# Joining the experts, the second cross attention and the feed-forward of a two-layer block into one program, combining expert results by tile pairs, and reordering the start of the first cross attention

## The edit

- Experts, second cross attention and feed-forward become one block without barriers between them. Buffers that used to be freed by the end of a block are carved out of each other's room, and waits on semaphores say when they are free. The ring of first-norm results of the feed-forward has 8 slots in place of 12.
- The expert results are read back by eight pairs (tile n of both batches) in place of four chunks, and each pair is added to X inside the turns of the second cross attention: pair 0 before turn 0, pairs 1 to 4 in turns 0 to 3, pairs 5 to 7 in turn 4. The inverse roots are made on GpSimd by power, pair by pair.
- Weights of the second cross attention are loaded during self attention, and its key and value blocks are made in the preparation of the experts.
- The first norm of the feed-forward, for its first four pairs, is done by VectorE in the draining turns 17 to 19 of the second cross attention. TensorE goes on to the feed-forward after the last tile of the cross attention is added.
- The first cross attention loads keys before values and X in four parts, takes statistics of eight tiles before its first turn and of the other eight in turn 1, and makes inverse roots on GpSimd instead of a square root on ScalarE.

```diff
-            pe.wait_ge(kv_in, 16 * KV_LOADS)
-
-            for w, bank0 in ((wk, 0), (wv, 1)):
-                for r in range(R):
-                    for k, rows in enumerate((P, C2)):
+            for w, bank0, arrived, loads in ((wk, 0, k_in, K_LOADS), (wv, 1, v_in, V_LOADS)):
+                pe.wait_ge(arrived, 16 * loads)
+                for k, rows in enumerate((P, C2)):
+                    for r in range(R):
                         mm = pe.matmul(ps_s[:, bank0, r // 2, (r % 2) * pair:(r % 2 + 1) * pair],
                                        w[0:rows, k, r * P:(r + 1) * P], ctx_sb[0:rows, k, :],
-                                       start=k == 0, stop=k == 1)
+                                       start=k == 0 and r % 2 == 0, stop=k == 1 and r % 2 == 1)
                 mm.then_inc(prep_pe, 1)
 
-            pe.wait_ge(w_in, 16 * LOADS)
+            pe.wait_ge(w_in, 16)
...
-                    pe.wait_ge(prep_dve, 1)
-                    pe.wait_ge(prep_dve, 2)
+                    if n < 2:
+                        pe.wait_ge(prep_dve, n + 1)
                     if n >= 2:
                         pe.wait_ge(prep_act, n - 1)
...
+            def statistics(n, quarters):
+
+                for q in quarters:
+                    dve.wait_ge(x_in[q], 16)
+                    for t in range(q * QUARTER, (q + 1) * QUARTER):
+                        dve.bn_stats(stats[:, t, :], X[:, t, :]).then_inc(s_stats, 1)
+                dve.wait_ge(s_stats, (n + 1) * 2 * QUARTER)
+                for q in quarters:
+                    for t in range(q * QUARTER, (q + 1) * QUARTER):
+                        dve.bn_aggr(mv[:, t, :], stats[:, t, :]).then_inc(s_aggr, 1)
+
+            statistics(0, FIRST_TILES)
+            dve.wait_ge(s_aggr, 2 * QUARTER)
+            dve.wait_ge(s_rstd, 2)
             for s in (normed, maxed, shifted, summed, inverted, added):
...
+                if is_turn(i, 1):
+                    statistics(1, LATER_TILES)
+                if is_turn(i, 5):
+                    dve.wait_ge(s_aggr, TILES)
+                    dve.wait_ge(s_rstd, 4)
                 if live(i - 5):
...
+            def inverse_roots(n, quarters):
+
+                pool.wait_ge(s_aggr, (n + 1) * 2 * QUARTER)
+                for q in quarters:
+                    pool.tensor_scalar(quarter(root, q), quarter(mv, q)[:, :, 1], EPS, None, ALU.add).then_inc(s_var, 1)
+                pool.wait_ge(s_var, 2 * n + 2)
+                for q in quarters:
+                    pool.tensor_tensor(quarter(rstd, q), quarter(root, q), quarter(minus_half, q), ALU.pow).then_inc(s_rstd, 1)
+
+            inverse_roots(0, FIRST_TILES)
...
+    def products(self, pe, C, keys, values):
+
+        pe.wait_ge(C.w_in, 16 * C.loads)
+        for to, w in ((keys, C.wk), (values, C.wv)):
+            for k, rows in enumerate((P, C2)):
+                for g in range(GROUPS1):
+                    mm = pe.matmul(to[:, g * BATCH * CTX:(g + 1) * BATCH * CTX], w[0:rows, k, g * P:(g + 1) * P], C.ctx[0:rows, k, :],
+                                   start=k == 0 and g == 0, stop=k == 1 and g == GROUPS1 - 1)
+            mm.then_inc(self.made, 1)
+
+    def build(self, dve, C, keys, values):
+
+        for n, (dst, made, bias) in enumerate(((self.kblk, keys, C.bk), (self.vT, values, C.bv))):
+            dve.wait_ge(self.made, n + 1)
+            for b in range(BATCH):
+                for g in range(GROUPS1):
+                    at = (g * BATCH + b) * CTX
+                    dve.scalar_tensor_tensor(
+                        out=dst[:, b, g, :].rearrange("p (h j) -> p h j", h=GH),
+                        in0=made[:, at:at + CTX].unsqueeze(1).to_broadcast([P, GH, CTX]),
+                        scalar=bias[:, g:g + 1], in1=C.mask[:, :].unsqueeze(2).to_broadcast([P, GH, CTX]),
...
+            sp.wait_ge(mla_in, 2 * c + 2)
+            sp.dma_start(mlad[c * CHUNK:(c + 1) * CHUNK, :].rearrange("(t p) d -> p t d", p=P),
+                         mla[:, c * CT:(c + 1) * CT, :]).then_inc(mla_out, 16)
+        sp.wait_ge(K.in_place, BATCH * GROUPS1)
...
+        mm.then_inc(folded, 1)
+
+        K.products(pe, C, keys, values)
+
...
+        K.turn(pe, 0, keys, values, ident)
+        for t in range(PROJECTED_FIRST):
+            project(t)
+        K.turn(pe, 1, keys, values, ident)
+        K.turn(pe, 2, keys, values, ident)
...
+        dve.wait_ge(folded, 1)
+        dve.tensor_tensor(rbb[:, :], ps_y[1][:, 0:EXPERTS], R.rb[:, :], ALU.add).then_inc(owr_in, 1)
+        K.build(dve, C, keys, values)
+        dve.wait_ge(num_in, 16 * CHUNKS)
+        dve.wait_ge(den_in, 16 * CHUNKS)
...
+    def combined_at(i):
+
+        return (i + 1,) if i < HEAD - 2 else range(HEAD - 1, PAIRS) if i == HEAD - 2 else ()
+
+    def sync(sp):
+        sp.wait_ge(H.out_made, SLOT_TILES)
+        prefetch(sp, F)
...
+        def combine(pair):
+
+            tiles = tuple(pair + TILES_PER_BATCH * b for b in range(BATCH))
+            dve.wait_ge(H.Y_in[pair], 16)
+            for n, done in enumerate((firsts, combined)):
+                for b, x in enumerate(tiles):
+                    if n:
+                        dve.wait_ge(firsts, 2 * pair + b + 1)
+                    dve.scalar_tensor_tensor(out=X[:, x, :], in0=Y[:, n, x, :], scalar=H.weight[:, n, x:x + 1], in1=X[:, x, :],
+                                             op0=ALU.mult, op1=ALU.add).then_inc(done, 1)
+            for b, x in enumerate(tiles):
+                dve.wait_ge(combined, 2 * pair + b + 1)
+                dve.bn_stats(stats[:, x, :], X[:, x, :]).then_inc(s_stats, 1)
+            for b, x in enumerate(tiles):
+                dve.wait_ge(s_stats, 2 * pair + b + 1)
+                dve.bn_aggr(mv[:, x, :], stats[:, x, :]).then_inc(s_aggr, 1)
+
+        dve.wait_ge(Q.step, 6)
+        combine(0)
+        dve.wait_ge(s_aggr, 2)
+        for s in (normed, *maxed, *shifted, *summed, *inverted, added):
+            dve.sem_inc(s, LEAD)
...
+                if isinstance(i, int):
+                    dve.wait_ge(s_rstd, min(i // 2 + 1, PAIRS))
+                    if i == HEAD - 1:
+                        dve.wait_ge(s_rstd, PAIRS)
+                x = tile_of(t, par)
+                dve.tensor_scalar(xn[:, par, :], X[:, x, :], mv[:, x, 0:1], rstd[:, bass.ds(x, 1)],
+                                  ALU.subtract, ALU.mult).then_inc(normed, 1)
+            if isinstance(i, int) and i < HEAD:
+                for pair in combined_at(i):
+                    combine(pair)
+            if live(i - 2):
+                t, s = i - 2, par
+                for g in range(GROUPS1):
...
+        def inverse_root(pair):
+
+            c = slice(pair, TILES, TILES_PER_BATCH)
+            pool.wait_ge(s_aggr, 2 * pair + 2)
+            pool.tensor_scalar(root[:, c], mv[:, c, 1], EPS, None, ALU.add).then_inc(s_var, 1)
+            pool.wait_ge(s_var, pair + 1)
+            pool.tensor_tensor(rstd[:, c], root[:, c], minus_half[:, :], ALU.pow).then_inc(s_rstd, 1)
+
...
+    EARLY = {1: (0,), 2: (1, 2), 3: (3,)}
+    EARLY_PAIRS = sum(len(p) for p in EARLY.values())
...
+        for g in range(GROUPS1):
+            pe.wait_ge(shifted[g], has(TILES - 1))
+            pe.wait_ge(pT_in[g], has(TILES - 1))
+        pe.wait_ge(qT_in, has(TILES - 1))
+        pe.wait_ge(cross_added, has(TILES - 1))
...
+    def early(dve, turn):
+
+        if turn == 0:
+            dve.wait_ge(W.v_in, 16 * W.vloads)
+            for n in range(EARLY_PAIRS):
+                aggregate(dve, n)
+        for n in EARLY.get(turn, ()):
+            first_norm(dve, n)
+
...
+        rooms = Rooms(m, R, Q)
+        K, H = CrossBlocks(Scope(nc, ctx, "xak"), rooms), Handover(Scope(nc, ctx, "hand"))
+        F = FfnWeights(Scope(nc, ctx, "ffnw"), rooms.of_w2)
+        moe = experts(m, X, rooms, R, Q, C, K, H, load_ternary, ident, aon, aod, ard, mlad, yd, w2)
+        S = Scope(nc, ctx, "xa1")
+        xa1, ended = cross(S, X, stats, rooms, C, Q, K, H, F, load_feed, lambda dve, turn: early(dve, turn), ident)
+        ffn, early = feed_forward(Scope(nc, ctx, "ffn"), X, stats, rooms, Q, F, H, ended, ident, identb, out)
 
+        @block.vector
+        def _(dve):
+            moe.vector(dve)
+            xa1.vector(dve)
+            ffn.vector(dve)
 
         @block.gpsimd
...
-            phase_xattn1(nc, X, stats, C, F,
-                         lambda sp: F.load(sp, a["fb1"], a["fb2"], a["g1"], a["n1"], a["g2"], a["n2"]), ident)
-            phase_ffn(nc, X, stats, Q, F, ident, identb, out)
+                    def ahead(sp, turn):
+                        R.load(sp, turn, a["ow"], a["ob"], a["rw"], a["rb"], a["b1"], a["b2"], a["w1"])
+                        if turn == 2:
+                            C.load_keys(sp, a["ctxT"], a["Wk1"], a["Wv1"], a["bk1"], a["bv1"], a["mask8"])
+                        if turn == 3:
+                            C.load_queries(sp, a["Wq1"], a["Wo1"], a["bq1"], a["bo1"])
+
```

(132 more changed lines are left out.)

1725 lines of the change are left out of this document (809 added, 916 removed).

## The computation

```python
x = x + _L0_xattn_ref(_layernorm(x), ctx_768, Wq, Wk, Wv, Wo, bo)        # 8 heads of 64, softmax over 77
x = x + _L0_ffn_ref(_layernorm(x), ...)
#   self attention over 1024 tokens, 16 heads with K and V of 8; output projection;
#   router: softmax over 8 experts, top 2, weights divided by their sum; every expert is
#   gelu(x @ w1 + b1) @ w2 + b2 (256 -> 512 -> 256); out = x + 0.3 * weighted sum
x = x + _L1_xattn_ref(_layernorm(x), ctx_768, Wq, bq, Wkv, bkv, Wo, bo)  # 16 heads of 16, softmax over 77
x = x + _L1_ffn_ref(_layernorm(x), ln1_g, ln1_b, w1, b1, ln2_g, ln2_b, w2, b2)
#   h = layernorm(x) * g + b; rows rounded to 8 bits, w1 to three values; h = gelu(h @ w1 + b1)
#   h = layernorm(h) * g2 + b2; rounded the same way; h @ w2 + b2      (256 -> 1024 -> 256)
```

## The kernel as it stood

| what | value |
|---|---|
| median of three runs | 1023.96 us |
| the profiled execution, its own time | 1027.26 us |
| span of the profile | 1025.4 us |
| granted TensorE clock, mean | 0.889 |
| TensorE matmul busy | 821.2 us (80%) |
| VectorE busy | 694.3 us (68%) |
| ScalarE busy | 576.4 us (56%) |
| GpSimd busy | 257.4 us (25%) |
| DMA | 52.37 MB, mean 51 GB/s |

### Profiler output for the unedited kernel

How to read it: one execution, slowest core, us unless ns; L and a number is a source line. 1 busy time by engine, 2 the same in 40 slices (tenths; PEclk the granted TensorE clock), 3 DMA queues, 4 the chain that set the end, 5 groups by cost and what they waited for, 6 DMA issues and landing times. The chain is left out here.

```text
span 1025.4 us, 17898 instructions
## 1 busy us (share of the span) xinstructions
PE 821.2 (80%) x6131; PEld 439.7 (43%) x6131; DVE 694.3 (68%) x1070; ACT 576.4 (56%) x1227; POOL 257.4 (25%) x331
## 2 busy tenths in 40 slices
PE   6899875589999999999836699999707788738774
PEld 4678643012222222222234366666505666513443
DVE  4478555999999999998027122432275999668895
ACT  0433222079999999999901245444203566429794
POOL 6144241000000000000000344554201744333331
PEclk9999978579999999999956799999955899966898
DMA  6000002100001010051165422122152000000000
GB/s 184 1 0 0 1 31 96 59 25 28 20 28 31 20 32 28 22 136 46 48 193 183 139 65 66 63 68 62 37 164 77 4 1 0 1 0 0 21 32 31
DMA packets 42315, 52.37 MB, mean 51 GB/s; under 512 B 7528, under 2 KB 33384, under 8 KB 42112
## 3 DMA queue, kind: packets, MB, share of 16 engines
q1 hardware_dynamic: 38496, 41.17, 13.2%
q0 software_dynamic: 3744, 10.23, 3.2%
HBM read 37.37 MB, written 13.76 MB: 50 GB/s over the span
## 5 line engine op out<-in xcount | busy, mean ns | idle before, releaser
L825 DVE TENSOR_REDUCE att_mh<-att_ps_m 128x2 f32<-128x1024 f32 x256 | 294.9, 1218 | 16.3 <-PE att_ps_m L753 16.1
L879 ACT ACTIVATE att_e<-att_ps_s 128x512 f32<-128x512 f32 x512 | 277.1, 596 | 19.4 <-PE att_ps_s L772 11.3
L788 PE MATMUL att_ps_o<-att_e,attn_v 128*32 128x256 f32 x2048 | 163.6, 392 | 6.6 <-ACT att_o L867 6.6
L753 PE MATMUL att_ps_m<-attn_k,attn_q 48*128 48x512 bf16 x512 | 104.5, 405 | 23.2 <-DVE att_mh L825 11.7
L772 PE MATMUL att_ps_s<-attn_q,attn_k 51*128 51x512 bf16 x512 | 101.3, 392 | 9.0 <-ACT att_e L879 8.0
L788 PEld LDWEIGHTS att_ps_o<-att_e,attn_v 128*32 128x32 f32 x2048 | 41.2, 108 | 111.2 <-issue 54.6
L1208 ACT ACTIVATE moe_mla<-moe_ps_g,rw_b 128x128 f32<-128x128 f32 x156 | 44.6, 369 | 76.9 <-PE moe_ps_g L1148 75.5
L1139 PE MATMUL moe_ps_h<-rw_w,moe_mla 128*128 x156 | 76.1, 611 | 0.3 <-issue 0.3
L836 POOL CAST att_mp<-att_mf 128x16 bf16<-128x16 f32 x16 | 3.1, 197 | 288.2 <-DVE att_mf L818 288.2
L1158 PE MATMUL moe_ps_y<-moe_w,moe_mla 128*128 x312 | 74.0, 380 | 1.3 <-ACT moe_mla L1208 1.3
L772 PEld LDWEIGHTS att_ps_s<-attn_q,attn_k 51*128 51x128 bf16 x512 | 25.0, 93 | 116.5 <-ACT att_e L879 109.7
(11 more groups left out here) (267 smaller groups left out, 1424.2 us busy)
## 6 DMA issues: line engine op xcount, KB each, us to landing
rw_w<-w_dram SPq DMA_DIRECT2D x8, 512.0 KB, 4.2
moe_w<-w_dram SPq DMA_DIRECT2D x8, 512.0 KB
rw_w<-moe_results SPq DMA_DIRECT2D x8, 512.0 KB, 7.5
qk_parts<-qkv_part SPq DMA_DIRECT2D x8, 384.0 KB, 3.2
X<-x_dram SPq DMA_DIRECT2D x1, 2048.0 KB, 11.4
moe_rows<-moe_mla SPq DMA_DIRECT2D x4, 512.0 KB, 2.9
out_dram<-X SPq DMA_DIRECT2D x8, 256.0 KB, 2.1
attn_q<-qk_parts SPq DMA_DIRECT2D x32, 48.0 KB
```

The costliest lines, as they stand in the source:

```text
L753: mm = pe.matmul(ps_m[:, i % 2, side, :], q[rows, s, c, t * P:(t + 1) * P], k[rows, g, c, half * 512:(half + 1) * 512], start=True, stop=True)
L788: mm = pe.matmul(ps_o[32 * j:32 * (j + 1), at], v[:, s // 2 % SLOTS, w, j, :], e[:, u % E_SLOTS, j, at], start=w == part == 0, stop=w == U ...
L825: dve.tensor_reduce(mh[:, s % 2, half, :, c, t], ps_m[:, i % 2, :, :], AX.X, ALU.max).then_inc(item_read, 1)
L879: act.activation(e[:, u % E_SLOTS, j, :], ps_s[:, n % BANKS, :], ACT.Exp).then_inc(step_read, 1)
```

## Measured

The kernel now needs 3.3% less time.

The changed kernel takes 990.15 us (median of four runs, 988.60 to 994.02) against 1023.94 us before; the ratio is 0.9674 with a 95% interval of 0.9645 to 0.9703, so it is 33.8 us faster. The profiled execution is the fastest of the four (988.60 us, span 986.8 us), and that of before took 1027.26 us, above its median, so the two traces lie 38.6 us apart, 4.8 us more than the medians.

What follows compares the result with a forecast made beforehand. The prediction took stages to keep their limits, with VectorE limiting the second cross attention, and gains to come from idle engines at three joints: 12 - 1.5 + 10.5 + 4.5 = 25.5 us, so 998.5 us, range 989 to 1008.

Steps and rivals of the forecast that it cites:

- Cross attention to feed-forward: Joint behind the second cross attention: TensorE starts 13.5 us earlier with four pairs normed in the drain, less 3: 10.5 us gained.
- Experts to cross attention: Joint behind the experts: first scores 26 us earlier, less about 14 us for five pairs still on VectorE: 12 us gained.
- The experts' preparation: Key and value blocks move into VectorE's 9.08 us wait; some copies and transposes land on the routing path: 1.5 us lost.
- First cross attention: Start of the kernel: first norm, at 31.81 us, about 4.5 us earlier with half the statistics and no table load ahead.
- The way to the other side: Combining stalls every pair, GpSimd's inverse roots add 1 to 2 us a feed-forward tile: 1028 us; chance of slower 0.04.

## Looking back

### Why the forecast held, and where its steps missed

The forecast was 998.5 us (989 to 1008), 25.5 us faster; measured were 990.15 us, 33.8 us faster, 1.15 us inside the range. The main cause is the one it gave: engines that stood idle at the joints between stages now have work there, while the limits inside the stages stayed. The two joints behind the experts and behind the second cross attention gave 22.7 us, and TensorE's idle time ahead of the feed-forward fell from 14.43 to 0.82 us. But two of its four terms were too small, one of them with the wrong sign, and it didn't see which part of the change makes the gain at the joint between experts and cross attention. The two misses, 6.8 and 4.1 us, point the same way and would have put the time just below the range; that it lies inside is in part luck, as 2.3 us were lost at the end of the kernel, which the forecast didn't have. Between the traces, which lie 38.6 us apart:

- **Cross attention to feed-forward, forecast 13.5 us less 3 for a longer drain (the turns in which the cross attention runs empty), 10.5 in all; measured 9.9, right.** TensorE starts the feed-forward 0.4 us after the last statistics began in place of 14.1. With no norm of the feed-forward made early, the gap was 9.4 us, the drain 3.7 us shorter and the kernel took 997.62 us. So the early norms fill 8.9 us of the gap and cost 3.7. The other 4.7 us, which the forecast put down to the early norms too, came from starting on the first pair's inverse roots (0.71 us) in place of a barrier, the aggregates of all tiles and one power over all 16 columns (2.99 us). The 3 us for the drain had the right size; about 1 of the 3.7 us measured is not VectorE's work but TensorE's clock: the granted clock of the last 5 us was 0.66 in place of 1.00, and the last projection took 2.07 us in place of 1.13.
- **Experts to cross attention, forecast 12 us, with 3 us of the drain's cost counted in the joint above; right in size, incomplete in its account.** The last statistics come 9.1 us sooner behind the last scatter, which holds the 3.7 us of the longer drain, so 12.8 us came out of this joint. The forecast said that only the combining that fits into the pipeline's filling would count, since VectorE limits the turns (busy 45.33 of 50 us). With all eight pairs combined before the first turn, the first scores come 16.4 us later and the end 0.3 us earlier: even that small part brought nothing. What brought 9.1 of the 12.8 us was moving the key and value blocks into the experts' preparation. With these put back at the start of the cross attention, combining by pairs left as it is, the stretch is 159.6 us again against 159.5 before, and the kernel takes 999.72 us. They cost VectorE 6.3 us and hold the first scores by a further 3.64 us; in the preparation they fall into a wait of 9.08 us, of which 1.62 are left. The forecast's size came out because its count of 9 us from the first pair to the first scores left these blocks out, without naming them as a gain. The other 3.7 us belong to the missing barrier and to the start on the first pair's roots; no run separates them.
- **The experts' preparation, forecast 1.5 us lost; wrong sign.** The path to the gather list, on which copies and transposes were forecast to land, did get longer, by 1.1 us (48.03 to 49.14 us after self attention's last copy). But the stage as a whole got 5.3 us shorter. The forecast priced the compute that came into this stage and put nothing for the loads that left it: with the loads of the cross weights gone from the queue, the 2 MB of ternary weights were issued 7.7 us before the first gather instead of 0.8 us behind it (544.68 against 552.36 us, 563.62 against 562.78). TensorE waited 6.1 us for gathered rows in place of 11.5. With the ternary load held back until the gather list was known, it waited 10.2 us again, and the stretch to the last scatter lost 3.7 of the 6.5 us.
- **First cross attention, forecast 4.5 us for half the statistics and no table load; measured 8.6.** TensorE starts 2.0 us sooner, with the keys loaded first. The step that missed is the sixteen products for keys and the sixteen for values, to which the forecast gave nothing: they took 6.55 us each and now take 4.77. Their order, all over 128 rows and then all over 64 instead of in turn, gives these 3.6 us: with the old order the first norm comes at 26.72 us in place of 23.17. The Trainium skill, TensorEngine Tiling (Array Packing), section Key Properties, states that changing the tiling mode, not just the tile, drains TensorE; these runs agree, with a pause of 0.31 us at each change between 128 and 64 rows in the row of the weight loads. Statistics and aggregates of half the tiles took 3.1 us less, as forecast. The table load, which the forecast counted too, gave nothing: from the last aggregate to the first norm lie 3.28 us of idle time on VectorE, for the power on GpSimd, where before adding, square root with its table load and reciprocal took 3.2 us.
- **Not in the forecast: 6.4 us of VectorE lost in the turn that combines three pairs.** Four combining operations took 8.04 us in place of 1.66, beside four operations of GpSimd (7.74 us together) that split a bias. With the splitting moved by a turn, the stretch moved with it, to two norm operations. The Trainium skill, SBUF — State Buffer, section Who interferes with whom, states that VectorE and GpSimd take one pair of ports by an exclusive lock, and that the loser blocks fully; the rows agree, as the four operations took about as long as the GpSimd operations beside them, the longest 2.35 us beside operations of 2.2 to 2.3. Yet the move made the stage only 0.7 us shorter (991.25 us): of the 6.2 us gained, 2.7 were stretched in the new place and 2.1 went into waits for TensorE.
- **Not in the forecast: 2.3 us at the end.** From the last result to the end of the span 7.95 us in place of 5.63, 7.9 to 8.0 in every run of the new form. The store lands in 2.1 us in both. What the rest is wasn't tried.

The way to the other side, a stall at every pair and a longer chain per tile in the feed-forward, didn't come about: the one stall was that of 6.4 us, and the feed-forward's body took 103.3 us against 104.7.

### What to carry to other kernels

Work that depends on nothing just computed, such as key and value blocks of a fixed context, belongs into a wait of an earlier stage; that gave more here than splitting the dependent work into pairs, which only moved load between turns of the engine that limits them. To price a joint, read what the limiting engine has to do on either side of it, and not how much earlier the first result appears: scores 16.4 us earlier were worth nothing at the end of the stage. When loads leave a stage, look at what stood behind them in the queue and what it then no longer meets.

### What the hardware showed

- TensorE: sixteen products over alternately 128 and 64 rows took 6.55 us, the same sixteen sorted by rows 4.77 us, in the same stretch of the span.
- VectorE beside GpSimd: operations from SBUF to SBUF stretched from about 0.4 us to 2.0 (four of them, 8.04 us) and to 2.52 us, while reductions and subtractions that read PSUM beside the same GpSimd operations kept their 0.8 us.
- In the changed kernel with the splitting moved, a VectorE operation of 0.4 us took 2.52 us (787.66 to 790.18), past the end of the GpSimd operation beside it at 788.86 and into the next ones (two of 2.42 us together from 788.82).
- The first gathers of 128 rows landed in 2.9 us in the median where the 2 MB load was issued 7.7 us ahead of them, in 4.3 us where it was issued 0.8 us ahead, and in 6.6 us where it was issued 0.8 us behind the first, with the loads of the cross weights ahead of it.
- TensorE's granted clock fell in the drain of the cross attention, behind 5 us in which it was busy for 1.97 us: 0.66 over the next 5 us, and four projection matmuls took 2.07 us in place of 1.13. 0.66 is a mean of its two levels, 1.00 (2.4 GHz) and 0.50 (1.2 GHz). Without early norms it stayed at 1.00 up to the end of the drain.
